# Last block of a fused attention and FFN kernel: order of the V product, separate PSUM banks, output in halves

**Trace summary.** One profiled execution on the slowest core, in us unless ns is written; L12 is line 12 of the kernel. 1 busy time (PEld: TensorE's weight loads), 2 busy tenths in 40 slices (PEclk: granted clock), 3 DMA queues, 4 the chain that ended last, 5 costly groups with the idle time before them and its releaser, 6 DMA issues.

```text
span 650.1 us, 12835 instructions; the slowest of 8 cores (641.8 to 650.1 us)
## 1 busy us (share of the span) xinstructions
PE 602.5 (93%) x4515; PEld 353.7 (54%) x4515; DVE 384.8 (59%) x604; ACT 282.6 (43%) x429; POOL 177.1 (27%) x218
## 2 busy tenths in 40 slices
PE   1799989999999989999899699999999999999993
PEld 0667745555545545545457456655555565555562
DVE  3478854767766666577653421366665665665662
ACT  2557426544455454443444241163344333344330
POOL 4532315042153242331543550001112111112112
PEclk9999999999999989999999999999999999999999
DMA  7972210959979989599779381068765677755685
GB/s 235 340 240 98 98 66 1 125 113 196 241 132 194 235 194 215 114 221 210 160 162 178 108 162 34 1 112 171 148 156 130 166 137 165 178 135 131 168 157 130
DMA packets 184286, 99.99 MB, mean 154 GB/s; under 512 B 170784, under 2 KB 170784, under 8 KB 183712
## 3 DMA queue, kind: packets, MB, share of 16 engines
q1 hardware_dynamic: 182064, 91.84, 64.2%
q10 hardware_dynamic: 2160, 7.34, 4.3%
HBM read 40.44 MB, written 16.78 MB: 88 GB/s over the span
## 4 chain that ended last, share of the span: by engine, by line
PE 75%; DVE 8%; POOL 7%; issue 5%; DMA 2%; ACT 1%; POOLq 1%; DVEq 0%; ACTq 0%
PE W L436 15%; PE W L437 14%; PE W L457 4%; PE W L459 4%; PE W L458 4%; PE PS L418 3%; PE PS L416 3%; PE PS L417 3%; POOL xio L1033 2%; DVE bnst L571 2%; DVE nm L656 2%; PE W L330 2%; PE W L386 2%; PE W L473 2%; PE W L334 2%
## 5 line engine op out<-in xcount | busy, mean ns | idle before, releaser
L436 PE MATMUL W<-q_sb,xTh 128*128 128x512 bf16 x512 | 195.5, 382 | 0.0
L437 PE MATMUL W<-q_sb,xTl 128*128 128x512 bf16 x512 | 195.3, 381 | 0.0
L1033 POOL TENSOR_TENSOR xio<-G,xio 128x1024 f32<-128x1024 f32 x32 | 75.4, 2356 | 272.7 <-DVE G L632 272.6
L874 ACT ACTIVATE A_sb<-PS,nmax 128x1024 f32<-128x1024 f32 x64 | 70.7, 1110 | 135.0 <-DVE nmax L659 135.0
L671 DVE TENSOR_TENSOR Al<-A_sb,Ah 128x1024 bf16<-128x1024 f32 x64 | 82.8, 1325 | 62.5 <-ACT Ah L883 62.4
L457 PE MATMUL W<-ATh,Vh 128*128 128x128 bf16 x512 | 87.4, 219 | 1.4 <-DVE G L632 1.4
L459 PE MATMUL W<-ATl,Vh 128*128 128x128 bf16 x512 | 87.4, 219 | 0.0
L458 PE MATMUL W<-ATh,Vl 128*128 128x128 bf16 x512 | 87.4, 219 | 0.0
L656 DVE TENSOR_REDUCE nm<-PS 128x1 f32<-128x1024 f32 x64 | 77.6, 1222 | 15.3 <-PE PS L418 13.8
L436 PEld LDWEIGHTS W<-q_sb,xTh 128*128 128x128 bf16 x512 | 50.4, 98 | 61.6 <-issue 2.2
L437 PEld LDWEIGHTS W<-q_sb,xTl 128*128 128x128 bf16 x512 | 50.4, 98 | 61.5 <-issue 1.9
(11 more groups left out here) (123 smaller groups left out, 945.2 us busy)
## 6 DMA issues: line engine op xcount, KB each, us to landing
xio<-x SPq DMA_DIRECT2D x32, 512.0 KB, 4.2
y<-xio SPq DMA_DIRECT2D x32, 512.0 KB, 3.1
xin<-x SPq DMA_DIRECT2D x20, 512.0 KB, 5.7
xin<-x ACTq DMA_DIRECT2D x12, 512.0 KB, 5.2
arena<-kern SPq DMA_DIRECT2D x4, 1024.0 KB, 11.0
ATh<-Ah SPq DMA_TRANSPOSE x64, 3.6
ATl<-Al SPq DMA_TRANSPOSE x64, 3.8
xio<-va SPq DMA_DIRECT2D x1, 576.0 KB, 9.1
```

The costliest lines, as they stand in the source:

```text
L436: e.matmul(ps, xT_chunk(xTh, c, b), mv_, start=c == 0, stop=False)
L437: e.matmul(ps, xT_chunk(xTl, c, b), mv_, start=False, stop=False)
L874: e.activation(A_sb[:, h * 1024:(h + 1) * 1024], PS[:, h * 1024:(h + 1) * 1024], Act.Exp, bias=nmax[:, i:i + 1], scale=1.0, accum_out=asum ...
L1033: e.tensor_tensor(xio[b % 2], G[b % 2][:, :], xio[b % 2], Alu.add).then_inc(g_out, 1)
```

**Old kernel.**

| what | value |
|---|---|
| time, median of 3 runs (range) | 649.41 us (647.36 to 673.49) |
| time of the profiled execution | 651.72 us |
| its span, slowest core (all cores) | 650.1 us (641.8 to 650.1) |
| TensorE busy | 602.5 us, 93% |
| VectorE, ScalarE, GpSimd busy | 384.8, 282.6, 177.1 us (59%, 43%, 27%) |
| DMA | 99.99 MB, mean 154 GB/s |

**Reference program.**

```python
xn = layernorm(x)                                # x: (16, 2048, 1024) float32
q, k, v = xn @ w_q, xn @ w_k, xn @ w_v           # head dimension 128
A = softmax(q @ k.T / sqrt(128))                 # for each sequence, 2048 x 2048
s = ((A @ v) * head_dim_mask) @ w_o
w = int4_quantize(kernel)                        # 1024 x 1024
g = silu(xn @ w + bias + (xn @ a) @ b)           # a: 1024 x 16, b: 16 x 1024
y = x + s * g
```

**Change tried.** It touches only block 31, the last one (`LAST`), and the end of the program. TensorE does `av(30)` between the two halves of block 31's FFN; h of block 30 is taken by ScalarE and VectorE ahead of their second FFN half. For block 31, ScalarE does exp and high part of the first half of A, and then of the second. The V product and the output product of block 31 go to banks of PS, where its scores were, so that they no longer wait for `w_half(30)`. The last output is added in two halves, one on GpSimd and one on VectorE, and stored in two halves from the queues of SyncE and ScalarE.

```diff
@@ -131,6 +131,7 @@
     ld_n = [sem(f"ld_n{i}") for i in range(4)]
     ld_res = [sem(f"ld_res{i}") for i in range(2)]
     st_y = [sem(f"st_y{i}") for i in range(2)]
+    st_last = sem("st_last")
     ld_va, ld_wq, ld_wk, ld_wo = sem("ld_va"), sem("ld_wq"), sem("ld_wk"), sem("ld_wo")
     ld_k = [sem(f"ld_k{i}") for i in range(4)]
     ld_mask, ld_b = sem("ld_mask"), sem("ld_b")
@@ -154,7 +155,7 @@
         sem("v_ql"), sem("v_kl"), sem("v_vl"), sem("v_xal"), sem("v_xt"))
     v_mx, v_nm, v_al, v_as, v_rc, v_rs = (
         sem("v_mx"), sem("v_nm"), sem("v_al"), sem("v_as"), sem("v_rc"), sem("v_rs"))
-    v_g, v_hl, v_w = sem("v_g"), sem("v_hl"), sem("v_w")
+    v_g, v_hl, v_w, v_out = sem("v_g"), sem("v_hl"), sem("v_w"), sem("v_out")
 
     a_vah, a_wqh, a_wkh = sem("a_vah"), sem("a_wqh"), sem("a_wkh")
     a_xn, a_xt, a_xh, a_kq = sem("a_xn"), sem("a_xt"), sem("a_xh"), sem("a_kq")
@@ -226,6 +227,16 @@
 
     def k_bank(g):
         return W[3][:, :] if g < NG else PS[:, 1024 + (g % 2) * 512:1024 + (g % 2 + 1) * 512]
+
+    LAST = 2 * NTB - 1
+
+    def h_bank(b):
+
+        return PS[:, 0:128] if b == LAST else W[3][:, 0:128]
+
+    def wo_bank(b, h):
+
+        return PS[:, (1 + h) * 512:(2 + h) * 512] if b == LAST else W[2 + h][:, :]
 
     def load_beside(e, b):
 
@@ -307,8 +318,10 @@
                 y_store(b - 2)
             a_transposes(b)
             res_load(b)
-        y_store(2 * NTB - 2)
-        y_store(2 * NTB - 1)
+        y_store(LAST - 1)
+        e.wait_ge(g_out, LAST + 1)
+        e.dma_start(y_hbm[LAST * 128:(LAST + 1) * 128, 0:512],
+                    xio[LAST % 2][:, 0:512]).then_inc(st_y[LAST % 2], 16)
         for i in range(2):
             e.wait_ge(st_y[i], 16 * NTB)
 
@@ -443,13 +456,14 @@
                      start=False, stop=True).then_inc(p_f, 1)
 
         def av(b):
-
-            if b > 0:
+            if b == LAST:
+                e.wait_ge(a_exp, 2 * b + 2)
+            elif b > 0:
                 e.wait_ge(v_w, 2 * b)
                 e.wait_ge(v_hl, b)
             if b % NTB == 0:
                 e.wait_ge(v_vl, (b // NTB + 1) * 8)
-            out = W[3][:, 0:128]
+            out = h_bank(b)
             for k in range(16):
                 ks = slice(k * 128, (k + 1) * 128)
                 if k % 8 == 0:
@@ -460,16 +474,15 @@
             mm.then_inc(p_av, 1)
 
         def wo(b):
-
             for h in range(2):
                 hs = slice(h * 512, (h + 1) * 512)
                 if h == 0:
                     e.wait_ge(v_hl, b + 1)
                     if b == 0:
                         e.wait_ge(g_wol, 1)
-                    if b % NTB > 0:
+                    if b % NTB > 0 and b != LAST:
                         e.wait_ge(v_w, 2 * (b - 1) + 1)
-                ps = W[2 + h][:, :]
+                ps = wo_bank(b, h)
                 e.matmul(ps, hTh[:, :], wo_h[:, hs], start=True, stop=False)
                 e.matmul(ps, hTh[:, :], wo_l[:, hs], start=False, stop=False)
                 e.matmul(ps, hTl[:, :], wo_h[:, hs], start=False, stop=True).then_inc(p_wo, 1)
@@ -480,8 +493,10 @@
                 if b >= b0 + 2:
                     wo(b - 2)
                 ffn(b, 0)
+                if b == LAST:
+                    av(b - 1)
                 ffn(b, 1)
-                if b > b0:
+                if b > b0 and b != LAST:
                     av(b - 1)
 
 
@@ -629,7 +644,7 @@
             if h == 0:
                 e.wait_ge(v_rs, b + 1)
                 e.wait_ge(v_g, 2 * b + 2)
-            e.scalar_tensor_tensor(G[b % 2][:, hs], W[2 + h][:, :], rs[:, b:b + 1],
+            e.scalar_tensor_tensor(G[b % 2][:, hs], wo_bank(b, h), rs[:, b:b + 1],
                                    G[b % 2][:, hs], Alu.mult, Alu.mult).then_inc(v_w, 1)
 
         def gate(b, h):
@@ -646,7 +661,7 @@
 
         def h_low(b):
             e.wait_ge(a_hh, b + 1)
-            e.tensor_tensor(hTl[:, :], W[3][:, 0:128], hTh[:, :], Alu.subtract).then_inc(v_hl, 1)
+            e.tensor_tensor(hTl[:, :], h_bank(b), hTh[:, :], Alu.subtract).then_inc(v_hl, 1)
 
         def attention(b0):
             for b in range(b0, b0 + NTB):
@@ -678,8 +693,10 @@
                 e.wait_ge(v_rc, b + 1)
                 e.tensor_scalar(rs[:, b:b + 1], arec[:, i:i + 1], invsc[:, 2:3], None,
                                 Alu.mult).then_inc(v_rs, 1)
+                if b == LAST:
+                    h_low(b - 1)
                 gate(b, 1)
-                if b > b0:
+                if b > b0 and b != LAST:
                     h_low(b - 1)
 
 
@@ -794,8 +811,13 @@
         w_half(2 * NTB - 2, 0)
         w_half(2 * NTB - 2, 1)
         h_low(2 * NTB - 1)
-        w_half(2 * NTB - 1, 0)
-        w_half(2 * NTB - 1, 1)
+        w_half(LAST, 0)
+        w_half(LAST, 1)
+
+        e.wait_ge(v_w, 2 * LAST + 2)
+        e.wait_ge(ld_res[LAST % 2], 16 * NTB)
+        e.tensor_tensor(xio[LAST % 2][:, 512:1024], G[LAST % 2][:, 512:1024],
+                        xio[LAST % 2][:, 512:1024], Alu.add).then_inc(v_out, 1)
 
     def scalar_program(e):
         def xT_high(b):
@@ -847,7 +869,14 @@
             e.wait_ge(p_av, b + 1)
             if b >= 1:
                 e.wait_ge(p_wo, 2 * b)
-            e.copy(hTh[:, :], W[3][:, 0:128]).then_inc(a_hh, 1)
+            e.copy(hTh[:, :], h_bank(b)).then_inc(a_hh, 1)
+
+        def a_high(b, h):
+            hs = slice(h * 1024, (h + 1) * 1024)
+            e.wait_ge(a_exp, 2 * b + h + 1)
+            if b >= 1:
+                e.wait_ge(t_a[h], 32 * b)
+            e.copy(Ah[:, hs], A_sb[:, hs]).then_inc(a_ah, 1)
 
         def gate_tanh(b, h):
             hs = slice(h * 512, (h + 1) * 512)
@@ -875,17 +904,18 @@
                                  PS[:, h * 1024:(h + 1) * 1024], Act.Exp, bias=nmax[:, i:i + 1],
                                  scale=1.0,
                                  accum_out=asum2[:, 2 * i + h:2 * i + h + 1]).then_inc(a_exp, 1)
-                for h in range(2):
-                    hs = slice(h * 1024, (h + 1) * 1024)
-                    e.wait_ge(a_exp, 2 * b + h + 1)
-                    if b >= 1:
-                        e.wait_ge(t_a[h], 32 * b)
-                    e.copy(Ah[:, hs], A_sb[:, hs]).then_inc(a_ah, 1)
+                    if b == LAST:
+                        a_high(b, h)
+                if b != LAST:
+                    a_high(b, 0)
+                    a_high(b, 1)
                 gate_tanh(b, 0)
                 if b0 == 0 and b in NORM:
                     x_high(NORM[b])
+                if b == LAST:
+                    h_high(b - 1)
                 gate_tanh(b, 1)
-                if b > b0:
+                if b > b0 and b != LAST:
                     h_high(b - 1)
                 if b0 == 0 and b in LOAD:
                     load_beside(e, LOAD[b])
@@ -984,7 +1014,11 @@
                 x_high(31)
             k_high(g)
         attention(NTB)
-        h_high(2 * NTB - 1)
+        h_high(LAST)
+        e.wait_ge(v_out, 1)
+        e.dma_start(y_hbm[LAST * 128:(LAST + 1) * 128, 512:1024],
+                    xio[LAST % 2][:, 512:1024]).then_inc(st_last, 16)
+        e.wait_ge(st_last, 16)
 
     def gpsimd_program(e):
         def inverse(b):
@@ -1075,8 +1109,12 @@
         for b in LATE[3:]:
             x_low(b)
         attention(NTB)
-        output(2 * NTB - 2)
-        output(2 * NTB - 1)
+        output(LAST - 1)
+
+        e.wait_ge(v_w, 2 * LAST + 1)
+        e.wait_ge(ld_res[LAST % 2], 16 * NTB)
+        e.tensor_tensor(xio[LAST % 2][:, 0:512], G[LAST % 2][:, 0:512],
+                        xio[LAST % 2][:, 0:512], Alu.add).then_inc(g_out, 1)
 
     with ctx:
         with nc.Block() as block:
```

**Forecast.** The prediction took a serial chain through all engines at the program's end as the bound. Gains of 1.9 (waits), 1.8 (last add) and 0.4 us (store) sum to 4.1 us: 649.4 becomes 645.3 us, range 642.0 to 648.8.

**After the run.** Faster: a run takes 0.54% less time than it did.

| | before | after |
|---|---|---|
| time, median (range) | 649.41 us (647.36 to 673.49) | 645.51 us (644.79 to 671.51) |
| ratio, 95% interval | | 0.9946 (0.9922 to 0.997) |
| span of the profiled execution, slowest core (all cores) | 650.1 us (641.8 to 650.1) | 643.5 us (639.7 to 643.5) |
| start of block 31's first score maximum to the end of the span, mean of 8 cores (range) | 28.37 us (28.33 to 28.42) | 25.09 us (24.87 to 25.31) |

The upper ends of the two ranges are executions in a slower state (in the one after the change, two cores were granted a TensorE clock of 0.95 instead of 0.99), and the ratio leaves them out. The ratio's interval stands for 1.9 to 5.1 us of 649.41, or 3.5 us in the middle. The last line of the table is a sharper measure: the kernels are the same up to there, and the eight cores agree within 0.1 us before and 0.5 us after.

What follows compares the result with a forecast made beforehand.

Steps and rivals of the forecast that it cites:

- TensorE's waits before the last V product go away: Between the FFN's end and block 31's V product, the new order and own banks take up to 2.4 us from the chain.
- The transposed attention sets a bound: Block 31's last transpose lands near 638.4 us, so its V product still waits 0.7 us; net gain about 1.9 us.
- the interleaved exp and copy may bring this forward by about 1 us: In block 31, VectorE would start the low parts before 628.11 us, so the last transpose may land about 1 us earlier.
- The size of that wait, 0.7 us: Waiting expected at block 31's V product for the last transpose of the attention to land: 0.7 us.
- The 4.4 us to landing: Block 31's last transpose issues at 633.96 us and needs about 4.4 us, so it lands near 638.4 us.
- the second half was wanted: Without idle, the last V product, which takes its second half after 1.4 us, would want it at about 636.7 us.
- The halves of the last add: Splitting the last output's add over GpSimd and VectorE ends it near 645.25 instead of 647.08 us, a gain of 1.8 us.
- VectorE does the other in about 0.7 us: In the last output's add, VectorE's half takes about 0.7 us, GpSimd's about 1.2 us; both end near 645.25 us.
- The store in halves: The last output's 2.7 us store, in two halves from two queues, gains perhaps 0.4 us.
- The way to be slower: ScalarE's wait for block 30's V product may delay gate, last products and transposes: about 3 us back, 652 us; over 2% slower 0.02.

**Why the prediction was right, and where its terms were off.**

The main cause: the end of the program is one serial chain, and the change shortens it in two places, by 3.28 us of its last 28.37 us (this is the stretch: from block 31's first score maximum to the end, mean of 8 cores). The new order and banks with a single last add and store gave 1.53 us; the halves of the last output put into the kernel before gave 1.61 us. Since the chain acts once, on the last of 32 blocks, the whole kernel moves by 0.54% (interval 0.30% to 0.78%). The forecast was 4.1 us, from 649.4 to 645.3 us; measured were 645.51 us and, by the stretch, 3.28 us. So the mechanism was right, and the sum was 0.8 us too large; that the median came within 0.2 us of the forecast is luck, since the interval of its gain is 1.9 to 5.1 us.

- **TensorE's waits before the last V product go away.** Right. TensorE was busy for 4.17 of the 6.60 us between the FFN's end and that product; after the change it is busy for 1.49 of 1.50 us. In the trace before, 1.38 us of that idle time ended when VectorE freed the bank, and the rest, about 1.05 us, with h of block 30; what the earlier V product and the banks gave each by itself was not tried apart.
- **The transposed attention sets a bound.** Right in kind: the last transpose of A had to land before the last V product could take its second half. The wait for it was forecast at 0.7 us; it is 1.04 us in the mean. The step that failed was "the interleaved exp and copy may bring this forward by about 1 us". VectorE's first low part does start 0.84 us earlier, at 5.55 instead of 6.39 us of the stretch, but there GpSimd is still adding block 29's residual, and the low part takes 2.38 us instead of the 1.23 that it takes without that add. The first transpose issues at 8.07 us in both kernels, and the last lands at 16.2 us before and 16.1 after (means). With ScalarE's old order put back into the changed kernel the stretch was 25.29 us against 25.09: the interleaving was worth 0.2 us at most, hardly more than the executions differ. With GpSimd's add of block 29 nearly left out it was 24.61 us. Why one of the four transposes takes longer to issue than the others (1.8 to 2.3 us after the change) was not found: leaving out the store of block 29 did not shorten it (25.17 us). For this piece 1.9 us were forecast and 1.53 measured; the forecast's own subtraction, 2.4 less 0.7, gave 1.7.
- **The size of that wait, 0.7 us.** That it came near the measured 1.04 us is luck: two slips of 0.5 us each stood in for the 1 us of the interleaving that did not come. The 4.4 us to landing are the median of two transposes; the last one took 3.9, so in the trace before it landed at 637.9 us and not at 638.4. And by the forecast's own terms the second half was wanted at 638.18 + 1.4 - 2.4 = 637.2 us, not at 636.7. With both put right and the interleaving's 1 us kept, the transpose would have landed at 636.9 us, and the forecast would have been no wait at all.
- **The halves of the last add.** The step that failed was "VectorE does the other in about 0.7 us". That is its time alone: 0.69 us with GpSimd's half cut to 8 columns. Beside GpSimd it took 1.19 us, after 0.17 us of idle time that the forecast did not have, and ended last, so of the 1.8 us forecast 1.2 came.
- **The store in halves.** 0.4 us were forecast, without a working; 0.45 us were gained from the last add to the end.
- **The way to be slower.** ScalarE's wait for block 30's V product before the second tanh was feared to delay the gate by about 3 us. It was 0.72 us, and cost nothing: the second tanh still waited 3.41 us for TensorE afterwards.

On the slowdown beside GpSimd, the Trainium skill, SBUF — State Buffer, "Who interferes with whom", states that a VectorE instruction with two SBUF inputs contends with a GpSimd instruction that reads SBUF, that the ports they share are an exclusive lock, and that issue order decides which of the two blocks. The trace agrees nearly in full: of the 1.29 us in which the first low part overlaps GpSimd's add it loses 1.15 (2.38 against 1.23), and of the 0.65 us of the last add it loses 0.50 (1.19 against 0.69).

**What to carry to other kernels.**

When a wait is taken out of a serial tail, look up when every other input of the freed step arrives: here 2.4 us of waits were removed, and the transposes' landing, hidden behind them until then, took 1.0 us of it back. Work that is started earlier also meets other work: VectorE's low part, 0.84 us earlier, ran into GpSimd's add and ended when it had ended before. Before an add is split over VectorE and GpSimd, take VectorE's price from an instance that runs beside GpSimd, not from one that runs alone.

**What the runs showed of the hardware.**

- VectorE's add of two SBUF operands, 512 float32 columns, took 0.69 us alone and 1.19 us beside a GpSimd add, while GpSimd's own add took 1.27 us, about half of its 2.35 us for 1024 columns.
- The issue of a 128x1024 bf16 transpose took 1.22 to 1.47 us on SyncE's queue, but in nearly every run and core one of the four of block 31 took longer, up to 2.64 us. In the kernel before it was the fourth (1.60 to 2.23 us), after the change the second (1.82 to 2.27 us), and with the store of block 29 left out the first or the second; with GpSimd's add of block 29 cut to 8 columns it was two of them on most cores. No run shows what causes it.
